# b1's two products of a half of z on separate sets of 32 partitions of TensorE

### What does this kernel compute?

```python
def _L0_ffn_ref(x, w1, b1, ln_g, ln_b, w2, b2):
    def bitlinear158(x, w, b):
        xq = act_quant(rms_norm(x))
        wq = weight_quant(w)
        return jnp.einsum('bsd,od->bso', xq, wq) + b
    h = jax.nn.silu(bitlinear158(x, w1, b1))
    h = jax.nn.gelu(h, approximate=False)
    h = layer_norm(h, ln_g, ln_b)
    return bitlinear158(h, w2, b2)
x = x + _L0_xattn_ref(_layernorm(x, axis=-1), ctx_2048, mask_BxS2_bk0)
x = x + _L0_ffn_ref(_layernorm(x, axis=-1), L0_ffn_w1, L0_ffn_b1, L0_ffn_ln_g, L0_ffn_ln_b, L0_ffn_w2, L0_ffn_b2)
```

### Which lines change?

b1's 2048 columns are laid out as four pieces of 512 on partitions 0, 32, 64 and 96 of `rows1`, 32 partitions each, nine of them in use. The factor rows stand four times in `brows`, once for each set of 32 partitions. Each of b1's four products of a tile then reads the 32 partitions of its own set instead of all 128. For this VectorE writes the inverse four times, GpSimd splits four copies, and VectorE's copy takes 128 partitions instead of 18. b1's rows are copied once as 128 x 512 instead of 9 x 2048, and the clearing of `rows1` goes; in its place the unused columns of `bpart1` are cleared. b2's product still runs over 128 partitions.

```diff
--- before.py
+++ after.py
@@ -28,6 +28,8 @@
 
 PARTS = 3
 ROWS = PARTS * PARTS
+BAND = 32
+BANDS = P // BAND
 
 STEPS = 2
 
@@ -70,11 +72,11 @@
         gain = sb("gain", [P, FF])
         beta = sb("beta", [P, FF])
 
-        rows1 = sb("rows1", [P, FF], BF16)
+        rows1 = sb("rows1", [P, CH], BF16)
 
         rows2 = sb("rows2", [P, D], BF16)
         braw = sb("braw", [P, B1W + B2W])
-        bpart1 = sb("bpart1", [P, B1W, ROWS], BF16)
+        bpart1 = sb("bpart1", [P, B1W, BAND], BF16)
         bpart2 = sb("bpart2", [P, B2W, 2 * ROWS], BF16)
         ident = sb("ident", [P, P])
         ident_b = sb("ident_b", [P, P], BF16)
@@ -121,7 +123,7 @@
         nbias = col("nbias"); psum_p = col("psum_p"); rsum = col("rsum")
         sum2 = col("sum2"); sq2 = col("sq2"); pv2 = col("pv2"); rho = col("rho")
         am1 = col("am1"); step1 = col("step1"); kq1 = col("kq1")
-        fac = sb("fac", [P, NS, 2]); inv = sb("inv", [P, NS, 2]); rest = sb("rest", [P, NS, 2])
+        fac = sb("fac", [P, NS, 2]); inv = sb("inv", [P, NS, BANDS, 2]); rest = sb("rest", [P, NS, BANDS, 2])
         bcols = sb("bcols", [P, BR, P], BF16)
         gsum = col("gsum"); nmu = col("nmu"); vsum = col("vsum"); ve = col("ve"); rstd = col("rstd")
         ysum = col("ysum"); pk = col("pk"); kap = col("kap")
@@ -136,7 +138,7 @@
         csum_ps = ba[:, 0:2 * P]
         read_ps = bb[:, :]
         tot_ps = acc[0][:, CH - 2:CH]
-        b1_ps = z_ps[0][0:ROWS, :].bitcast(BF16)
+        b1_ps = z_ps[0][:, 0:CH // 2].bitcast(BF16)
         b2_ps = acc[1][0:2 * ROWS, 0:D // 2].bitcast(BF16)
 
         s_x = [sem(f"x_landed{i}") for i in range(XR)]
@@ -542,7 +544,9 @@
                 pe.wait_ge(s_identb, 1)
                 pe.wait_ge(s_bsplit, 7)
                 for j in range(B1W):
-                    mm = pe.transpose(b1_ps[:, j * P:(j + 1) * P], bpart1[:, j, :], ident_b[:, :])
+                    g = j * P // CH
+                    cols = slice(j * P - g * CH, (j + 1) * P - g * CH)
+                    mm = pe.transpose(b1_ps[g * BAND:(g + 1) * BAND, cols], bpart1[:, j, :], ident_b[:, :])
                 mm.then_inc(s_bturn[0], 1)
 
             def turn_b2():
@@ -615,8 +619,8 @@
                                   start=(k == 0), stop=False)
                 pe.wait_ge(s_brow, t + 1)
                 for c in range(2):
-                    f0 = h * HALF + c * CH
-                    mm = pe.matmul(z_ps[h][:, c * CH:(c + 1) * CH], brows[:, t % 4, :], rows1[:, f0:f0 + CH],
+                    band = slice((2 * h + c) * BAND, (2 * h + c + 1) * BAND)
+                    mm = pe.matmul(z_ps[h][:, c * CH:(c + 1) * CH], brows[band, t % 4, :], rows1[band, :],
                                    start=False, stop=True)
                 mm.then_inc(s_z[h], 1)
 
@@ -1144,12 +1148,11 @@
 
             def copy_b1():
                 act.wait_ge(s_bturn[0], 1)
-                act.wait_ge(s_zero, 2)
-                act.activation(rows1[0:ROWS, :], b1_ps, ACT.Copy).then_inc(s_rows[0], 1)
+                act.activation(rows1[:, :], b1_ps, ACT.Copy).then_inc(s_rows[0], 1)
 
             def copy_b2():
                 act.wait_ge(s_bturn[1], 1)
-                act.wait_ge(s_zero, 2)
+                act.wait_ge(s_zero, 1)
                 act.activation(rows2[0:2 * ROWS, :], b2_ps, ACT.Copy).then_inc(s_rows[1], 1)
 
             def exp_scores(t):
@@ -1491,7 +1494,6 @@
             pool.memset(ones_b[:, :], 1.0).then_inc(s_const, 1)
             pool.memset(fac[:, :, :], 1.0).then_inc(s_const, 1)
             pool.memset(rows2[:, :], 0.0).then_inc(s_zero, 1)
-            pool.memset(rows1[:, :], 0.0).then_inc(s_zero, 1)
 
             def split_bias():
                 b1, b2 = braw[:, 0:B1W], braw[:, B1W:B1W + B2W]
@@ -1499,6 +1501,7 @@
                 pool.wait_ge(s_b1, 16)
                 pool.wait_ge(s_b2, 16)
                 pool.memset(bpart2[:, :, 0:ROWS], 0.0)
+                pool.memset(bpart1[:, :, ROWS:BAND], 0.0)
                 for j in range(PARTS):
 
                     wait(pool, s_bsplit, 3 * j)
@@ -1561,10 +1564,11 @@
 
             def split_factors(s, n):
                 of = slice(s, s + n)
-                v = inv[:, of, :]
-                left = rest[:, of, :]
-                cols = bcols[:, s % BR:s % BR + n, 0:2 * ROWS].rearrange("p s (a r) -> p s a r", r=ROWS)
-                wide = (P, n, 2, PARTS)
+                v = inv[:, of, :, :].rearrange("p s g a -> p (s g) a")
+                left = rest[:, of, :, :].rearrange("p s g a -> p (s g) a")
+                cols = bcols[:, s % BR:s % BR + n, :].rearrange("p s (g c) -> p (s g) c", c=BAND)
+                cols = cols[:, :, 0:2 * ROWS].rearrange("p s (a r) -> p s a r", r=ROWS)
+                wide = (P, n * BANDS, 2, PARTS)
                 if s == 0:
                     pool.wait_ge(s_bset, 2)
                 wait(pool, s_turned, s + n - BR)
@@ -1935,7 +1939,7 @@
                 of = slice(s, s + n)
                 wait(dve, s_zs, min(s + n, NT))
                 wait(dve, s_os, s + n - LAG)
-                dve.reciprocal(inv[:, of, :], fac[:, of, :]).then_inc(s_inv, n)
+                dve.reciprocal(inv[:, of, :, :], fac[:, of, :].unsqueeze(2).to_broadcast((P, n, BANDS, 2))).then_inc(s_inv, n)
 
             def copy_factors(s):
                 b = s - LAG
@@ -1945,8 +1949,8 @@
                 wait(dve, s_z[0], min(s - 3, NT))
                 wait(dve, s_z[1], min(s - 3, NT))
                 wait(dve, s_acc[1], b - 3)
-                turned_ps = acc[max(b, 0) % 2][0:2 * ROWS, 0:P // 2].bitcast(BF16)
-                dve.tensor_copy(brows[0:2 * ROWS, s % 4, :], turned_ps).then_inc(s_brow, 1)
+                turned_ps = acc[max(b, 0) % 2][:, 0:P // 2].bitcast(BF16)
+                dve.tensor_copy(brows[:, s % 4, :], turned_ps).then_inc(s_brow, 1)
 
             def gained(t):
                 if t == 0:
```

### What did one profiled run look like?

The page is one execution under the profiler, slowest core; times in us unless marked ns, Lnnn a source line. Parts: engine busy times, 40 slices in busy tenths (PEclk is TensorE's granted clock), DMA queues, the critical chain, the costliest instruction groups (busy, mean ns, idle before and its releaser), DMA issues. The chain is left out here.

```text
span 427.0 us, 6923 instructions
## 1 busy us (share of the span) xinstructions
PE 380.3 (89%) x1850; PEld 202.9 (48%) x1878; DVE 375.3 (88%) x604; ACT 382.0 (89%) x517; POOL 289.4 (68%) x403
## 2 busy tenths in 40 slices
PE   3788987688989999999999999989999996899886
PEld 2566443435545553644454445555455442344342
DVE  5269769979999889989989999989999879999992
ACT  1397899998999999999899999999899999999950
POOL 5448398876588866764795579587567766567960
PEclk9899999999999999999999999999999996999999
DMA  7998991457675678558569756594655433084485
GB/s 250 410 322 270 365 343 64 129 155 173 162 182 113 178 179 221 110 161 212 149 148 268 188 142 169 178 219 100 165 138 127 88 61 62 2 192 104 80 208 133
DMA packets 110390, 73.88 MB, mean 173 GB/s; under 512 B 87048, under 2 KB 87056, under 8 KB 109584
## 3 DMA queue, kind: packets, MB, share of 16 engines
q1 hardware_dynamic: 110352, 73.43, 64.2%
HBM read 44.05 MB, written 8.39 MB: 123 GB/s over the span
## 5 line engine op out<-in xcount | busy, mean ns | idle before, releaser
L614 PE MATMUL z<-w1q,q1T 128*128 128x512 f16 x512 | 122.6, 383 | 4.1 <-ACT hid L1187 3.7
L639 PE MATMUL acc<-w2q,q2T 128*128 128x512 f16 x512 | 117.3, 379 | 1.0 <-ACT prob L1158 0.8
L614 PEld LDWEIGHTS z<-w1q,q1T 128*128 128x128 f16 x512 | 49.4, 98 | 65.1 <-ACT hid L1187 9.4
L1960 DVE SCALAR_TENSOR_TENSOR hid<-hid,nmu,gain 128x2048 f32<-128x2048 f32 x32 | 78.0, 2436 | 0.3 <-POOL nmu L1583 0.3
L1969 DVE SCALAR_TENSOR_TENSOR hid<-hid,rstd,beta 128x2048 f32<-128x2048 f32 x32 | 75.5, 2361 | 2.4 <-POOL rstd L1591 2.2
L639 PEld LDWEIGHTS acc<-w2q,q2T 128*128 128x128 f16 x512 | 49.9, 98 | 57.5 <-issue 0.9
L1974 DVE TENSOR_REDUCE am<-hid 128x1 f32<-128x2048 f32 x32 | 72.5, 2267 | 0.1
L1187 ACT ACTIVATE hid<-z,fac 128x1024 f32<-128x1024 f32 x64 | 70.4, 1115 | 2.2 <-PE z L619 2.0
L1209 ACT ACTIVATE junk_l<-hid 128x2048 bf16<-128x2048 f32 x32 | 61.0, 1906 | 8.1 <-DVE hid L1969 8.0
L1198 ACT ACTIVATE junk_v<-hid,gsum 128x2048 bf16<-128x2048 f32 x32 | 63.7, 1990 | 0.1
L1193 ACT ACTIVATE hid<-hid 128x2048 f32<-128x2048 f32 x32 | 60.9, 1904 | 0.2
(11 more groups left out here) (104 smaller groups left out, 591.7 us busy)
## 6 DMA issues: line engine op xcount, KB each, us to landing
ctxT<-in_ctxT_dram SPq DMA_DIRECT2D x32, 256.0 KB, 3.6
xs<-in_x_dram SPq DMA_DIRECT2D x32, 256.0 KB, 4.0
xT<-in_xT_dram SPq DMA_DIRECT2D x32, 256.0 KB, 3.3
ctx<-in_ctx_dram SPq DMA_DIRECT2D x32, 256.0 KB, 3.6
out_dram<-xs SPq DMA_DIRECT2D x32, 256.0 KB, 3.0
hid<-in_w1T_dram SPq DMA_DIRECT2D x4, 1024.0 KB, 9.8
hid<-in_w2T_dram SPq DMA_DIRECT2D x4, 1024.0 KB, 7.6
gain<-in_g_dram SPq DMA_DIRECT2D x1, 1024.0 KB, 11.3
```

Source lines behind the costliest of these rows:

```text
L614: pe.matmul(z_ps[h][:, c * CH:(c + 1) * CH], q1T[:, t % 4, k, :], w1q[:, k, f0:f0 + CH], start=(k == 0), stop=False)
L639: mm = pe.matmul(a, q2T[:, t % 2, c, :], w2q[:, c, :], start=False, stop=(c == FC - 1))
L1960: dve.scalar_tensor_tensor(out=hid[:, row_of(t), :], in0=hid[:, t % HR, :], scalar=nmu[:, t:t + 1], in1=gain[:, :], op0=ALU.add, op1=ALU.m ...
```

### What were the times without the change?

| | before |
|---|---|
| device time, median of 3 runs | 427.76 us (427.35 to 428.19) |
| profiled execution, span | 427.0 us |
| TensorE matmuls busy | 380.3 us (89%) |
| VectorE busy | 375.3 us (88%) |
| ScalarE busy | 382.0 us (89%) |
| GpSimd busy | 289.4 us (68%) |
| b1's products (L619), mean of one | 384 ns |

### Faster or slower?

The edit cost 0.51% of the run time.

The changed kernel took 429.63 us (429.06 to 430.73, 6 runs) against 427.6 us (426.87 to 428.19, 6 runs): a ratio of 1.0051, 95% interval 1.0038 to 1.0065. It is slower by about 2.2 us by that ratio, and by 2.0 us between the medians.

The account below looks back on a forecast made before the run. The prediction held that no single engine bounds the kernel: TensorE, VectorE and ScalarE are busy 88 to 89% of the span. It summed 427.8 - 2.0 (TensorE) + 0.7 (wider split) = 426.5 us, between 423.6 and 430.2 us.

Parts of the forecast that it names:

- the gain on TensorE: b1 pairs give back 13.8 us of TensorE time over 64 pairs, of which 2.0 us was counted at the end.
- the price of the wider split: GpSimd's 21 splits grow by about 0.2 us each, 4.2 us; half of TensorE's seven waits put 0.7 us on the path.
- the two products run side by side: On TensorE, a pair of b1 products on separate sets of partitions was expected to run at the same time.
- a pair gives back up to 0.215 us of TensorE: A b1 pair, holding TensorE for 0.43 us, would free up to 0.215 us; 64 pairs make 13.8 us.
- strongest way to a slower kernel: TensorE empties at each change between 128 and 32 partitions, about 0.165 us each, 7.7 us in all: 430.4 us, chance 0.25.
- about 15% of TensorE's time reaches the end: Of TensorE's gain about 15%, 2.0 us, shortens the kernel; most becomes idle time behind ScalarE and VectorE.
- the shorter copy of b1's rows counts for nothing: Copying b1's rows falls from 1.87 us to about 0.6 us, counted as nothing because GpSimd rounds w1 beside what follows.

### Why was the prediction wrong?

**What happened.** The forecast was 1.3 us less time; the kernel took about 2.2 us more. The main cause of the loss is that the factors are inverted and split four times over. With the wider inverse and split alone in the kernel before, the time rose by 0.57% (interval 0.41 to 0.73%), to 429.91 us from 427.5 us. With the change in place but the inverse and the split of one copy, which leaves b1 out of the columns from 512 on and keeps TensorE's products as they are in the change, it was 426.89 us, a ratio of 0.9994 (0.9981 to 1.0006). The whole change cost 0.51%. Two terms of the sum failed, by about as much each: the gain on TensorE was put at 2.0 us, and with all but the wide split in place the ratio makes it 0.3 us, not to be told from none (between 0.8 us gained and 0.3 us lost); the price of the wider split was put at 0.7 us and came out at 2.4 us. Had only one of the two failed, the sum would have been some 0.4 us above the kernel before.

**That the two products run side by side.** This held. The second product of a pair starts 3 ns after the first, against 216 ns. The Trainium skill (TensorE: Matmul & The Clock Gate, The mechanism) says that matmuls on different sets of rows run concurrently and start some 4 ns apart; the trace agrees.

**That a pair gives back up to 0.215 us of TensorE.** This step failed. The pair begins 96 ns later after the last f16 product than a product of 128 partitions would, and the product behind it begins 317 ns after the second of the pair, 101 ns more than the 216 ns from one product of 512 columns to the next in a stream of full ones. From the last f16 product to the product behind the pair it was 648 ns and is 632 ns. The gain is 16 ns a pair, 1.0 us of TensorE over 64 pairs, not 13.8 us. With two 32-partition products on one set, where the second starts 226 ns after the first, much the same two gaps appear (96 and 91 ns) and the stretch is 844 ns, so the gaps belong to the change of shape and not to the overlap. The prediction's strongest way to a slower kernel was that TensorE loses a tail of 165 ns at each change between 128 and 32 partitions, 7.7 us of TensorE in all; at about 100 ns for each change it is a draw. That this rival's time, 430.4 us, lies near the measured one is luck: with the inverse and the split of one copy, these changes of shape did not make the kernel slower. The Trainium skill (TensorEngine Tiling (Array Packing), Key Properties) says that a change of tiling mode drains TensorE; the gaps of 96 and 101 ns agree with it.

**That about 15% of TensorE's time reaches the end.** The share was put down without a working, so that it came near is in part luck: with 12.5 us more on TensorE, by 32-partition products on one set, the kernel took 2.0 us more, 16% (interval 9 to 23%). That is the price of added time; what time given back is worth was not measured, as there was next to none.

**That the wider split costs 0.7 us.** This step failed too, and it is where the loss came from. The length of the split was right: undisturbed, the four steps on GpSimd took 1.44 us for two tiles instead of 1.25 us, so the 0.2 us of the forecast. The forecast left out the inverse, 247 ns instead of 172 ns on VectorE, and with it an inverse and split took 1.85 us instead of 1.59 us. And it counted the longer split on half of the seven waits of TensorE for it alone. These waits came to 8.0 us before and 8.2 us with one copy, and to 8.7 us in the changed kernel and 10.0 us with the wider inverse and split alone. The price was 2.4 us, and the traces show three ways to it. VectorE's list is fixed, and the step behind the inverse started 0.07 to 0.08 us later at most inverses, 1.1 us in all. TensorE turns the factors in a fixed list, and the scores and readouts behind the turn start later by what the split is longer: VectorE's addition of one readout stood 0.27 us later, counted from the inverse. And GpSimd has a fixed list too: a step of 0.19 us, a few steps behind a split, slipped behind the start of a long step of VectorE, took 2.22 us beside it, and made VectorE's softmax wait 0.48 us; at the softmax 1.3 us arose in all. Little of this was made good: the changed kernel ended 2.5 us behind the one with the inverse and split of one copy, both counted from the first product of z. The kernel before and the one with the wider inverse and split alone show the same 1.1 us and 1.3 us at the same places. These are readings of one execution of each kernel.

**That the shorter copy of b1's rows counts for nothing.** The copy fell from 1.87 us to 0.60 us, as forecast. Its effect was not measured by itself; with all but the wide split in place the time is not distinguishable from before.

No run has the wider inverse without the wider split, so how the 2.4 us divide between the two is not shown beyond these readings.

### What carries over to other kernels?

Laying small products on separate sets of partitions in the midst of full ones gave back only what the overlap saved beyond the two changes of shape: here 213 ns saved against 197 ns spent, for two products of 512 columns. Data that are laid out several times have to be made by someone; where a chain of short steps feeds engines with a fixed order, its length can count for much: 0.26 us more in each cycle of two tiles, some 4.4 us over 17 cycles, cost 2.4 us here, while 12.5 us more work on TensorE cost 2.0 us. Count a longer step in its own engine's list first, if that engine is as full as VectorE here, 88% of the span. When a step on a less busy engine grows, ask what stands behind it in its own list and beside which long step that will now fall.

### What did the runs show of the hardware that was not expected?

- A change between products of 128 and of 32 partitions cost TensorE 96 ns on the way in and 91 to 101 ns on the way out, and the weight loads of the pair were not issued beside the products ahead of them (58 waits, 24.8 us in all; 58 waits, 25.3 us, where both products read one set).
- GpSimd's and VectorE's short steps here grow slowly with their size: GpSimd's cast took 0.20 us for 12 elements of a partition and 0.25 us for 48 (medians), and VectorE's inverse 172 ns for 4 and 247 ns for 16 (means).
- A GpSimd step of two elements took 0.19 us by itself and 2.22 us when it began 0.18 us after a VectorE step of 2048 columns with two inputs; it ended with that step.
